# Packed attention batches, 252 in place of 272, and weight copies between DRAM tensors in 2 KB runs

**Profile.** The page is one execution under the profiler, slowest core; times in us unless marked ns, Lnnn a source line. Parts: engine busy times, 40 slices in busy tenths (PEclk is TensorE's granted clock), DMA queues, the critical chain, the costliest instruction groups (busy, mean ns, idle before and its releaser), DMA issues.

```text
span 2841.6 us, 58955 instructions; the slowest of 8 cores (2810.3 to 2841.6 us)
## 1 busy us (share of the span) xinstructions
PE 2776.6 (98%) x20516; PEld 1658.0 (58%) x20516; DVE 1444.9 (51%) x2666; ACT 1291.4 (45%) x2312; POOL 316.8 (11%) x531
## 2 busy tenths in 40 slices
PE   6999999989999999999999999999999999999999
PEld 3544444434444446666666666666666666666666
DVE  5522222222232356666666666656656656666664
ACT  4528878869889843233223223323323223333231
POOL 3310000000000011111111011111110011111101
PEclk9999999999999999999999999999999999999999
DMA  8537899896644478777777787777778977777765
GB/s 187 145 71 108 99 90 123 107 91 111 95 73 99 90 146 152 122 132 132 122 132 132 216 157 132 124 130 131 126 129 203 174 130 133 126 133 134 124 138 106
DMA packets 137515, 362.53 MB, mean 128 GB/s; under 512 B 31184, under 2 KB 53840, under 8 KB 136784
## 3 DMA queue, kind: packets, MB, share of 16 engines
q0 software_dynamic: 73728, 255.88, 59.9%
q1 hardware_dynamic: 61200, 91.72, 12.3%
q10 hardware_dynamic: 2304, 11.17, 1.3%
HBM read 564.24 MB, written 50.33 MB: 216 GB/s over the span
## 4 chain that ended last, share of the span: by engine, by line
PE 93%; DMA 2%; issue 2%; ACT 1%; DVE 1%; POOL 0%; another core or an unknown queue 0%; DVEq 0%; POOLq 0%; ACTq 0%; SPq 0%
PE PS L524 61%; PE PS L425 16%; PE PS L440 5%; PE PS L456 4%; PE PS L403 2%; PE PS L422 2%; PE PS L384 1%; PE PS L374 1%; DMA Wk<-Wk 1%; DMA xin<-xk 1%; ACT eT L594 1%; DMA W<-h_d 1%; ACT Q L583 0%; PE PS L465 0%; DVE st L666 0%
## 5 line engine op out<-in xcount | busy, mean ns | idle before, releaser
L613 ACT ACTIVATE ROW<-ROW,cv 128x342 f32<-128x342 f32 (+1 forms) x384 | 222.8, 580 | 950.8 <-DVE ROW L825 950.8
L594 ACT ACTIVATE eT<-PS,p 128x512 bf16<-128x512 f32 x972 | 593.3, 695 | 117.0 <-PE PS L440 111.1
L425 PE MATMUL PS<-XN,W 128*128 128x512 bf16 x2048 | 570.2, 385 | 10.3 <-issue 7.1
L524 PE MATMUL PS<-Bh,W 128*128 128x342 bf16 (+1 forms) x2688 | 402.9, 308 | 0.0
L524 PE MATMUL PS<-Ah,W 128*128 128x342 bf16 (+1 forms) x2496 | 374.2, 308 | 0.0
L524 PEld LDWEIGHTS PS<-Bh,W 128*128 128x128 bf16 x2688 | 261.2, 97 | 132.0
L524 PEld LDWEIGHTS PS<-Ah,W 128*128 128x128 bf16 x2496 | 242.7, 97 | 122.5
L732 DVE SCALAR_TENSOR_TENSOR TH<-TH,PS 128x512 f32<-128x512 f32 x128 | 87.9, 687 | 412.1 <-ACT TH L574 408.3
L524 PE MATMUL PS<-Bt,X 128*128 128x342 bf16 (+1 forms) x1792 | 280.1, 308 | 1.3 <-DVE X L811 1.3
L524 PE MATMUL PS<-Bt,W 128*128 128x342 bf16 (+1 forms) x1792 | 280.1, 308 | 0.0
L456 PEld LDWEIGHTS PS<-V,eT 128*128 128x128 bf16 x3888 | 191.8, 98 | 142.9 <-issue 20.1
(11 more groups left out here) (91 smaller groups left out, 2462.0 us busy)
## 6 DMA issues: line engine op xcount, KB each, us to landing
W<-h2sl POOLq DMA_DIRECT2D x192, 512.0 KB, 7.1
W<-h1sl POOLq DMA_DIRECT2D x156, 512.0 KB, 7.2
W<-w POOLq DMA_DIRECT2D x64, 512.0 KB, 8.7
W<-w_d SPq DMA_DIRECT2D x48, 512.0 KB, 6.8
xin<-xk SPq DMA_DIRECT2D x32, 512.0 KB, 6.4
W<-h_d SPq DMA_DIRECT2D x24, 512.0 KB, 8.8
w_d<-w3sl POOLq DMA_DIRECT2D x8, 1024.0 KB, 19.4
h_d<-h1sl POOLq DMA_DIRECT2D x6, 1024.0 KB, 21.0
```

Source lines behind the costliest of these rows:

```text
L425: t = e.matmul(bank, W12[j % NW12][:, 0 if kind == "w1" else 1, i, :], own(i, tc), start=(i == 0), stop=(i == 7))
L524: m = e.matmul(bank[:, 0:n], W[r][:, c, :], ops[PRODUCTS[r]][:, c, 0:n], start=(c == 0), stop=(c == 15))
L594: e.activation(eT[(n + k) % 8][:, :], BK[RING[M_OF[n + k] % 4]], AF.Exp, bias=p2[:, h * 32 + kt:h * 32 + kt + 1], scale=0.125).then_inc(s_ ...
L613: e.activation(R_[:, 0:n], R_[:, 0:n], AF.Gelu, bias=0.0, scale=cv[:, c0:c0 + 1]).then_inc(s_ac, 1)
```

**Starting point.**

| what | value |
|---|---|
| time, median of 3 | 2820.66 us (2817.15 to 2825.74) |
| the profiled execution's own time | 2843.19 us |
| span of its slowest core (core 1) | 2841.6 us |
| spans of cores 0 to 7 | 2837.6, 2841.6, 2823.8, 2811.7, 2825.3, 2810.3, 2828.5, 2819.3 us |
| TensorE busy | 2776.6 us, 98% |
| ScalarE, VectorE busy | 1291.4 us, 45%; 1444.9 us, 51% |
| exponentials (L594) | x972, 593.3 us busy |
| scores (L440), values (L456), gated fillers (L425) | 167.4, 208.1, 570.2 us busy |
| weight load of a gated filler, issue to landing | 8.7 us, 512 KB, x64 |
| slab copy for w3, for h1, issue to landing | 19.4 us x8, 21.0 us x6, 1024 KB each |

**Computes.**

```python
x = L0_attn_inputs                       # (4, 4096, 1024) fp32
xn = layernorm(x)
# attention: 16 heads of 64, with a bias that grows with the key's position
scores = q @ k.T / 8 + slope[h] * (key_pos - query_pos)
attn = softmax(scores) @ v               # then @ Wo + bo
# feed-forward, ternary weights with a scale for each output row
h = silu(xn @ w1.T * s1) * (xn @ w2.T * s2)      # 4096 hidden
h = gelu(h @ h1.T * sh1)                         # 4096 x 4096
h = gelu(h @ h2.T * sh2)                         # 4096 x 4096
ffn = h @ w3.T * s3
return x + attn_out + ffn
```

**Modification.** Batches are packed anew: key tiles of one pair of heads are taken in order until a batch holds four score tiles (or the next key tile would not fit), so a batch can hold four one-sided key tiles. That gives 252 batches. The values of a batch of more than two key tiles are split in two halves around the filler's first two matmuls. As one filler goes with a batch, 20 more (36 in place of 16) run behind the attention; the operand sums stay with the last 16 of them. The 14 slab copies use an access pattern of runs of 1024 elements (2 KB written, 4 KB read) in place of 4096 elements (8 KB written, 16 KB read); the bytes and the layout in DRAM are the same.

```diff
--- before.py
+++ after.py
@@ -81,14 +81,25 @@
 OTHER_HALF_DONE = max(n for n, u in enumerate(UNITS) if (u[1] if u[0] == "V" else 4 * u[2]) > 15) + 1
 
 
-BATCHES = [[(qc, P, k) for k in range(kt, min(kt + 2, NKT))]
-           for qc in range(4) for P in PAIR_ORDER for kt in range(PK0[P], NKT, 2)]
-NB = len(BATCHES)
-
-
 def sides(P, kt):
     return [s for s in (0, 1) if kt >= KT0[2 * P + s]]
 
+
+def packed(P):
+
+    got, room = [], 0
+    for kt in range(PK0[P], NKT):
+        need = len(sides(P, kt))
+        if need > room:
+            got.append([])
+            room = 4
+        got[-1].append(kt)
+        room -= need
+    return got
+
+
+BATCHES = [[(qc, P, kt) for kt in kts] for qc in range(4) for P in PAIR_ORDER for kts in packed(P)]
+NB = len(BATCHES)
 
 
 N0 = {}
@@ -474,12 +485,13 @@
                     scores(*ev)
             if b:
                 fill(b - 1, 4, 8)
-            if prev:
-                values(*prev[0])
+            first = (len(prev) + 1) // 2
+            for ev in prev[:first]:
+                values(*ev)
             if b < NB:
                 fill(b, 0, 2)
-            if len(prev) == 2:
-                values(*prev[1])
+            for ev in prev[first:]:
+                values(*ev)
             if b - 1 in G_DONE:
                 transposed(G_DONE[b - 1])
             if b < NB:
@@ -785,7 +797,8 @@
         e.wait_ge(s_av, NS)
         for f in range(NB, NF):
             finish_fill(f)
-            operand_sums(0, f - NB)
+            if f >= NF - 16:
+                operand_sums(0, f - (NF - 16))
 
         def half_sum(J, k, h):
             if J == NJ:
@@ -952,6 +965,10 @@
             c = 16 * (int(k[1]) - 1)
             e.dma_start(QW[k][J % 2][:, :, :], slab[:, c:c + 16, :]).then_inc(l_q[k][J % 2], 16)
 
+        def copy_slab(to, of, s):
+            e.dma_start(to.rearrange("p (a c) n -> a p (c n)", a=4),
+                        of.rearrange("p (a c) n -> a p (c n)", a=4)).then_inc(s, 16)
+
         def after_fill(f):
             kind, k = FILL[f]
             j = k // 2
@@ -961,9 +978,9 @@
                     load_gated(j + NW12)
                 if j % 5 == 1 and j < 5 * 2 * NCAST:
                     c = j // 5
-                    e.dma_start(h1_d[c], h1sl[c % NCAST + 16 * (c // NCAST)]).then_inc(l_h1, 16)
+                    copy_slab(h1_d[c], h1sl[c % NCAST + 16 * (c // NCAST)], l_h1)
                 if j % 5 == 3 and j < 40:
-                    e.dma_start(w3_d[j // 5], w3sl[j // 5]).then_inc(l_w3[j // 5], 16)
+                    copy_slab(w3_d[j // 5], w3sl[j // 5], l_w3[j // 5])
             elif kind == "wo" and k >= 24:
                 if k == 24:
                     e.wait_ge(l_cp, 16 * 8)
```

**Predicted.** The prediction took TensorE to bound the attention stage. From 2820.7 us it took 8 us for idle gaps during slab copies and 4 us for packing, giving 2808.7 us, predicted as 2809 us, range 2799 to 2822 us.

**Outcome.** Change in run time: -0.28%.

The changed kernel takes 2815.62 us in the median of nine runs, beside 2825.3 us for the kernel before in the same comparison. The ratio is 0.9972 (0.9963 to 0.9981), which on 2825.3 us is 7.9 us less. The profiled execution takes 2813.31 us.

The account below looks back on a forecast made before the run.

Parts of the forecast that it names:

- Where the time was: Attention stage: TensorE bounds it; during slab copies (300 to 700 us) it idles 22.5 us on core 1, 5.4 on core 5.
- The size of the gaps: TensorE's idle gaps during slab copies: about 8 us to be had, from timed median 2820.66 us against core 5's 2810.3 us.
- The price of a gap in the profiled execution: Core 1 during slab copies: shorter packets should bring it near core 5, about 17 us in the profiled execution.
- Why the gaps went: During slab copies, small transfers such as an engine's instructions are held up behind long packets; shorter packets remove about 8 us.
- The packing: Attention batches on TensorE: twenty merges of two two-tile batches into one save 0.22 us each, 4 us in all.
- The way to the other side: Attention: exponentials delay scores 0.1 us in each of 252 batches, copies lengthen without freeing anything; 2842 us, chance of slower 0.09.

Follow-up runs that it names:

- quarters: The kernel before with each slab copy in four pieces of 32 partitions, issued one after each of four gated weight tiles; ratio 1.0003 (0.9989 to 1.0017).

**Why the size was off, and why the gaps went.**

The main cause: the kernel is faster by 0.28% (0.9972, 0.9963 to 0.9981) since two costs of TensorE in the attention stage are gone. One is its gaps while weight slabs are copied between DRAM tensors. The new access pattern of the copies alone measured 0.9983 (0.9974 to 0.9992), 4.8 us of 2818. The other is some 4 us of matmul time that the dense packing saves; alone it measured 0.9993 (0.9983 to 1.0003), and on top of the new access pattern it took 3.6 us off the slowest core. "Issue waits" below are idle times of TensorE for which the profile shows no releaser.

- **Where the time was: right.** The forecast took TensorE as the bound of the attention stage, with gaps while slabs are copied. Core 1 idled 22.5 us of 400 us before and 2.7 us after; its 21.2 us of issue waits fell to none. With the copies cut to 1/128 of their bytes they were gone too (1.9 us at most on any core). Of the 21.2 us, 3.4 us were one wait at 1028 us with no copy under way, so not every issue wait is due to a copy.
- **The size of the gaps: the step that failed.** The forecast took the timed median (2820.66 us) less the span of the quickest core of one profiled execution (2810.3 us), and from this 10 us allowed 8 us for the gaps. All copies together cost 4.5 us (ratio 0.9984 with the copies all but left out, 0.9975 to 0.9993). The difference was not gaps alone. Some 1.5 us of it are what a timed execution takes beyond its slowest core's span. And in the median over the timed executions with the new access pattern alone the cores still span from 2803.4 to 2812.1 us, 8.7 us apart; before it was 2803.9 to 2816.4 us. So the slowest core gained 4.3 us and the quickest 0.5. Most of the spread is of other origin: in the profile with the new access pattern alone the cores begin their scores between 215.1 and 222.3 us, and before between 216.1 and 222.4 us.
- **The price of a gap in the profiled execution: too small.** The forecast expected about 17 us on core 1, its idle time less that of core 5. With the new access pattern alone the time of core 1 from its first score to the third stage fell from 847.7 to 812.7 us, 35.0 us. The idle time was 21.2 us of it; the forecast left out that the granted clock of TensorE fell to 0.50 behind long gaps, for 23.9 us before and 3.4 us with the new access pattern, which makes some 10 us more.
- **Why the gaps went: wrong.** The forecast held that long packets stood ahead of small transfers. Long packets (32 KB, 4.9 us) were there, but their length is not what decides. With 512-byte packets on all 16 DMA engines 3.4 to 7.0 us of issue waits were back on four cores of eight; with 32 KB packets on four engines they were at most 1.6 us on the four cores read. They also stayed with 16 KB packets on 16 engines (2.8 to 9.3 us on every core), and were small on two engines with 4 KB packets (1.1 us while slabs are copied). What all the forms that copy whole slabs without gaps share is that the packet counts put the copy on two or four engines. The change did that unnamed: its outer dimension of 4 puts a copy on four engines.
- **The packing: right in size.** Forecast: 4 us from 20 merges, each of two batches into one, of 0.22 us. The timeline gives 0.20 us a merge, and the time from the first score to the third stage of a core without issue waits falls from about 812.5 to 808 us, 4.5 us. Alone, with the old copies, it moved the quickest core's span by 5.1 us but the slowest core's by 2.0 us; that gaps on the slowest core hid the rest is likely, but the interval (0.9983 to 1.0003) does not show it. On top of the new access pattern the slowest core's span falls from 2812.1 to 2808.5 us, 3.6 us. The waits for ScalarE's context copy grew by 1.5 us (2.9 to 4.4), and in the first profiled execution of the changed kernel three cores waited 4.1 to 5.3 us once at the end of attention, which a second one shows on one core only, for 2.5 us.
- **The sum.** Forecast 8 + 4 = 12 us, with 2809 us in a range of 2799 to 2822 us. Measured 7.9 us, and 8.5 us when the changed kernel was timed again on another chip (0.9970 of 2818.0), about 4.5 + 4. The time of 2815.62 us is only 5.0 us under the first median of before, which itself was 2820.66 us in three runs, 2825.3 us in nine and 2818.0 us on another chip.
- **The way to the other side: not here, but near.** Copies did get longer, from 19.4 to 40.8 us, without cost, as the gated weights are loaded five tiles ahead. With the copy on two engines (58.2 us) TensorE waited for those weights, 36.3 us on core 3, and the ratio was 1.0167. The denser batches did not make the exponentials late: TensorE's waits for them are 1.7 us on core 1, and ScalarE is busy for 0.90 of the stretch from 300 to 700 us there (359.33 us of 400), the share that was forecast.

That the issue waits are waits for instructions is borne out in part by the packet records. With 512-byte packets on 16 engines all six issue waits of 1.2 us and more ended 1.5 to 1.7 us after the end of a 16 KB packet of the instruction queue. In the kernel before, 12 of 27 such waits on the eight cores ended 1.2 to 2.0 us after one; at the rate of these packets chance alone would give about two. Before the other 15 the last such packet had ended 1.0 us or 2.2 to 5.3 us earlier, and the records do not say which compute engine a packet was for. It fits, too, that ScalarE once stood idle for 2.85 us until 471.21 us on core 1 before, although TensorE had computed its scores from 468.31 to 468.92 us. The Trainium skill, "Runtime: NRT & Kernel Launch", section "Instruction fetch mechanics", says that instructions stream in 16 KiB blocks through a DMA queue of each sequencer; the trace agrees on the size (175 packets, 2.87 MB, 16.4 KB each). The same skill, "DMA: Bandwidth & Descriptors", section "Queues, rings and completion order", has each DMA engine switch between queues only behind a whole packet, a group of typically 9 to 17 descriptors; no run here shows whether a packet of the records is such a group. Short packets alone did not free the instructions here: with 512 bytes on 16 engines the waits were back.

What stays open is how a copy on all engines delays such a block. Fewer engines also made the copy slower (about 36 us or 30 us on four, 19 us on 16), and no run separates free engines from the lower rate of the copy. The forms with 4 KB runs, quarters, 512-byte packets and 32 KB packets on four engines were profiled once each, and not on one chip.

**What to carry to other kernels.**

Before a spread between the cores is booked as gain, subtract the part that a run without the suspected cost still has, since here 8.7 of 12.5 us stayed. An edit of an access pattern changes more than the length of its runs: count the packets by size before and after, as they tell on how many DMA engines the data lies. A background copy that nobody waits for may be better on few engines, as long as what shares its queue is loaded far enough ahead. Price a gap of TensorE with the granted clock behind it, and not by its length alone.

**What the runs showed of the hardware.**

- A contiguous DRAM copy of 1 MB with a cast went as 32 packets of 32 KB, in the kernel before of 4.9 us each in the median, 6.7 bytes a nanosecond; packets of 2 KB took 0.17 us and of 4 KB 0.32 us, 12 to 13 bytes a nanosecond. With the 32 KB packets on four engines in place of 16 their median was 2.5 us.
- A copy on four engines landed in 36 us with 2 KB packets and in 30 us with 32 KB ones, and on two in 58 us, beside 19 us on 16, so the time grew less than the engines fell.
- The empty shares of a copy are in the records as 4-byte packets: for each engine without data as many as an engine with data has real ones (128 with 2 KB and 4 KB packets, 8 with 32 KB ones on four engines).
- At TensorE's five longest issue waits, of 2.3 to 4.4 us, on core 1 of the kernel before, the granted clock fell from 1.00 to 0.50, for 20.5 us in all.
- Issuing a copy of 2048 packets took GpSimd 1.11 us in place of 0.51 us.
